# The second query operand filled by DMAs from the first, and the position table's spreads on another queue

### What does this kernel compute?

```python
q = (xn @ Wq).reshape(b, n, HEADS, DIM_HEAD).transpose(0, 2, 1, 3)
k, v = (kv[..., :DIM_HEAD], kv[..., DIM_HEAD:])      # one head, null key put in front
q = l2norm(q) * q_scale                              # layers 2 and 3
k = l2norm(k) * k_scale
sim = jnp.einsum('bhid,bjd->bhij', q, k) * SCALE
bias = rel_pos_bias(n, w0, b0, g0, w1, b1, g1, w2, b2, q.dtype)   # layer 1: an input
sim = jnp.where(causal, neg, sim + attn_bias)
out = jnp.einsum('bhij,bjd->bhid', jax.nn.softmax(sim, axis=-1), v)
x = x + ln(out.transpose(0, 2, 1, 3).reshape(b, n, HEADS * DIM_HEAD) @ Wout, g_out)
```

### Which lines change?

The ScalarE copy to `q_ones` is left out. A DMA on ScalarE's queue copies partitions 0 to 63 of `q_stack` into `q_ones` instead, one per group, issued one head after the group's place; TensorE waits for it before the first scores of the group, beside `q_ready`. The two spreads move to SyncE's queue, which has the bias loads, each with a semaphore of its own.

```diff
             def relative_bias(l):
-                sp.wait_ge(rel_bias_out, 32)
+                sp.wait_ge(rel_bias_out[l], 16)
                 sp.dma_start(bias[:, l], rel_bias[l].rearrange("h p c -> p h c")).then_inc(bias_in[l], 16)
...
             attention_bias(2)
+            sp.wait_ge(m_out_sb, 2)
+            sp.wait_ge(pool_consts, POOL_CONSTS)
+            spread_relative(0)
             sp.wait_ge(logits_ready, HEADS * BATCH * 2)
             attention_bias(3)
             sp.wait_ge(logits_ready, HEADS * BATCH * 3)
             relative_bias(0)
+            spread_relative(1)
             sp.wait_ge(logits_ready, HEADS * BATCH * 4)
             relative_bias(1)
...
-                act.copy(q_ones[0:DH, b, hs, :].rearrange("p h c -> p (h c)"), misc[g % 2][0:DH, :])
                 act.copy(q_stack[:, b, hs, :].rearrange("p h c -> p (h c)"), misc[g % 2][:]
                          ).then_inc(q_ready, 1)
+
+            def queries_ones(m, g):
+
+                act.wait_ge(q_ready, m.count(GROUPS, g + 1))
+                b, hs = m.c % BATCH, slice(GROUP * g, GROUP * (g + 1))
+                act.dma_start(q_ones[0:DH, b, hs, :].bitcast(F32), q_stack[0:DH, b, hs, :].bitcast(F32)
+                              ).then_inc(q_ones_in[g], 16)
...
                 for i, k, h in heads_of(s):
+                    if h == 0 and layer * STEPS + s >= 1:
+                        for g in at(HEADS - 1, earlier["queries_t"]):
+                            queries_ones(Step(layer, s), g)
+                    if m.exists():
+                        for g in at(h - 1, places["queries_t"]):
+                            queries_ones(m, g)
...
                 if h0 % GROUP == 0:
                     pe.wait_ge(q_ready, step.count(GROUPS, h0 // GROUP + 1))
+                    pe.wait_ge(q_ones_in[h0 // GROUP], 16 * step.count(1, 1))
```

More of the change, by code:

```diff
@@ L312, in build @@
             "ident_in", "x_in", "consts_in", "route_in", "expert_in", "mlp_in"))
-        attn_in, mask_in, rel_bias_out, out_done = (sem(n) for n in (
-            "attn_in", "mask_in", "rel_bias_out", "out_done"))
-        bias_in = [sem("bias_in0"), sem("bias_in1")]
+        attn_in, mask_in, out_done = (sem(n) for n in ("attn_in", "mask_in", "out_done"))
+        bias_in, rel_bias_out = ([sem(f"{n}{l}") for l in range(2)] for n in ("bias_in", "rel_bias_out"))
+        q_ones_in = [sem(f"q_ones_in{g}") for g in range(GROUPS)]
         pool_consts, tables_made, ones_made = (sem(n) for n in ("pool_consts", "tables_made", "ones_made"))
@@ L408, in attention_bias, with spread_relative @@
                              ).then_inc(bias_in[t % 2], 16)
+            def spread_relative(l):
+                skewed = bass.AP(m_bias, l * (SEQ + P) + P - 1, [[2 * (SEQ + P), HEADS], [-1, P], [1, SEQ]])
+                sp.dma_start(rel_bias[l], skewed).then_inc(rel_bias_out[l], 16)
             def relative_bias(l):
-                sp.wait_ge(rel_bias_out, 32)
+                sp.wait_ge(rel_bias_out[l], 16)
                 sp.dma_start(bias[:, l], rel_bias[l].rearrange("h p c -> p h c")).then_inc(bias_in[l], 16)
@@ L670, in _ @@
                 queries_t(first, g)
+            for g in range(GROUPS):
+                queries_ones(first, g)
             def step(layer, s):
-                places = SCALAR_AT_WIDE if lot(lots_of(s)[0])[1] == 1 else SCALAR_AT_NARROW
+                wide, was_wide = (lot(lots_of(max(j, 0))[0])[1] == 1 for j in (s, s - 1))
+                places = SCALAR_AT_WIDE if wide else SCALAR_AT_NARROW
+                earlier = SCALAR_AT_WIDE if was_wide else SCALAR_AT_NARROW
                 m, before = Step(layer, s + 1), Step(layer, s - 1)
                 for i, k, h in heads_of(s):
+                    if h == 0 and layer * STEPS + s >= 1:
[4 more added lines that the diff above has]
+                            queries_ones(m, g)
                     if k == lot(i)[0]:
@@ L693, in step @@
                         queries_t(m, g)
[L695 to L701, removed]
             for s in range(BEFORE_LOOP):
                 step(0, s)
-            spread_relative(0)
             for layer in range(LAYERS - 1):
@@ L707, in _ @@
                     step(layer, s)
-                    if (layer, s) == (0, 3):
-                        spread_relative(1)
             for s in range(BEFORE_LOOP, STEPS):
```

### What does the profiler show before the change?

One profiled execution on the slowest core, in us unless ns is written; L12 is line 12 of the kernel. 1 busy time (PEld: TensorE's weight loads), 2 busy tenths in 40 slices (PEclk: granted clock), 3 DMA queues, 4 the chain that ended last, 5 costly groups with the idle time before them and its releaser, 6 DMA issues.

```text
span 722.4 us, 13825 instructions
## 1 busy us (share of the span) xinstructions
PE 642.8 (89%) x4196; PEld 479.3 (66%) x4196; DVE 515.3 (71%) x1796; ACT 502.7 (70%) x1399; POOL 268.9 (37%) x294
## 2 busy tenths in 40 slices
PE   5886898889999999879889899999878889999996
PEld 5452776667776767657666676777655666676774
DVE  2868156767767767775877787867777878787764
ACT  1511556787778788676778779788668777868862
POOL 2473114233123132642653352441654365254100
PEclk9989689999999999986999999999999999999999
DMA  7700400999995101400000000000000000000000
GB/s 206 194 1 0 117 1 15 233 117 197 198 118 183 53 1 64 171 1 1 2 1 1 1 1 2 1 1 2 1 1 5 5 5 0 5 1 5 5 2 7
DMA packets 26903, 34.81 MB, mean 48 GB/s; under 512 B 4800, under 2 KB 15424, under 8 KB 26832
## 3 DMA queue, kind: packets, MB, share of 16 engines
q1 hardware_dynamic: 21552, 25.01, 10.9%
q10 hardware_dynamic: 5280, 8.93, 9.7%
HBM read 25.03 MB, written 8.91 MB: 47 GB/s over the span
## 4 chain that ended last, share of the span: by engine, by line
PE 55%; ACT 21%; issue 11%; DVE 11%; DMA 1%; ACTq 0%; SPq 0%; DVEq 0%; POOL 0%; POOLq 0%
PE bank L1115 45%; PE bank L1287 8%; ACT probs L642 6%; ACT q_ones L624 4%; ACT q_stack L625 4%; ACT probs_t L656 2%; DVE probs L950 2%; PE bank L1327 1%; ACT o_t L633 1%; DVE o_t L987 1%; ACT q_n L613 1%; DMA x_res<-in_x 1%; DVE values L896 1%; ACT xn_t L601 1%; DVE k_split L906 1%
## 5 line engine op out<-in xcount | busy, mean ns | idle before, releaser
L950 DVE CUSTOM_DVE_ANT_0 probs<-bank,bias,neg_null 128x128 f32<-128x128 f32 (+3 forms) x384 | 203.2, 548 | 122.5 <-PE bank L1115 114.6
L642 ACT ACTIVATE probs<-probs,neg_max 128x128 f32<-128x128 f32 (+3 forms) x384 | 217.3, 571 | 56.4 <-DVE neg_max L950 55.4
L656 ACT COPY probs_t<-bank 128x512 f32<-128x512 f32 (+2 forms) x216 | 111.9, 520 | 74.4 <-PE bank L1287 73.7
L1115 PE MATMUL bank<-keys,q_stack 128*128 128x128 f32 (+3 forms) x384 | 158.7, 424 | 0.0
L1287 PE MATMUL bank<-ident,probs 128*128 128x128 f32 x960 | 154.4, 276 | 2.1 <-ACT probs_t L656 1.8
L1115 PE MATMUL bank<-probs_t,values 128*64 128x256 f32 x960 | 126.2, 392 | 12.2 <-DVE o_t L987 7.9
L1287 PEld LDWEIGHTS bank<-ident,probs 128*128 128x128 f32 x960 | 117.0, 141 | 20.1 <-issue 3.0
L1115 PE MATMUL bank<-keys,q_ones 128*128 128x128 f32 (+3 forms) x384 | 122.4, 329 | 0.0
L504 POOL COPY r_b<-r_denom 128x512 f32<-128x512 f32 x48 | 29.5, 614 | 193.8 <-DVE null_w L979 193.8
L1115 PEld LDWEIGHTS bank<-keys,q_stack 128*128 128x128 f32 x384 | 76.4, 199 | 28.0 <-issue 24.6
L1115 PEld LDWEIGHTS bank<-probs_t,values 128*64 128x64 f32 x960 | 61.5, 137 | 50.0 <-issue 21.1
(11 more groups left out here) (151 smaller groups left out, 916.7 us busy)
## 6 DMA issues: line engine op xcount, KB each, us to landing
rel_bias<-m_bias ACTq DMA_DIRECT2D x2, 4096.0 KB, 46.3
bias<-rel_bias SPq DMA_DIRECT2D x2, 4096.0 KB, 14.8
bias<-in_attn_bias SPq DMA_DIRECT2D x1, 4096.0 KB, 35.6
bias<-in_attn_bias SPq DMA_DIRECT2D x1, 3072.0 KB, 29.1
bias<-in_attn_bias SPq DMA_DIRECT2D x1, 2048.0 KB, 9.7
w_q<-in_w_q SPq DMA_DIRECT2D x1, 1536.0 KB, 7.5
bias<-in_attn_bias SPq DMA_DIRECT2D x1, 1024.0 KB, 9.3
x_res<-in_x SPq DMA_DIRECT2D x2, 256.0 KB, 5.3
```

The costliest lines, as they stand in the source:

```text
L642: act.activation(probs[:, i % RING, cols], probs[:, i % RING, cols], ACT.Exp, bias=neg_max[:, s % BATCH, h:h + 1], scale=-1.0, accum_out=s ...
L656: act.copy(probs_t[:, i % T_RING, 0:n * w], probs_t_bank[i % 2][:, 0:n * w]).then_inc(copied_scalar, 1)
L950: dve.tensor_tensor_reduce(probs[:, i % RING, cols], scores_ps[i % 2][:, cols], part[:, h, :], -1.0, neg_null[:, s % BATCH, h:h + 1], ALU. ...
L1115: return pe.matmul(to, stationary, moving, start=start, stop=stop, skip_group_check=True)
```

### How long did it take before?

| | |
|---|---|
| median of 3 runs (lowest, highest) | 722.71 us (719.58, 723.1) |
| the profiled execution's own time | 724.23 us |
| its span in the trace | 722.4 us |
| mean granted TensorE clock | 0.964 |
| TensorE busy | 642.8 us (89%) |
| VectorE busy | 515.3 us (71%) |
| ScalarE busy | 502.7 us (70%) |
| copies to `q_ones` (line 624) | 96, 56.1 us, mean 584 ns |
| copies to `q_stack` (line 625) | 96, 56.8 us, mean 592 ns |
| chain that ended last: TensorE, ScalarE, VectorE | 55%, 21%, 11% |
| of it `q_ones` and `q_stack` copies | 4% and 4% |

### What did the forecast say?

TensorE, busy 89% of the span, was taken to wait for ScalarE's serial query copies at each step's end. From 722.7 us, minus 24 saved, plus 16 given back at boundaries: 714.7, about 715 us, range 697 to 733.

### Faster or slower?

New time over old: 1.0881, so slower.

With the change the kernel takes 785.33 us (median of 4 runs) against 721.72 us before: the ratio is 1.0881, 95% interval 1.0823 to 1.0939. One of the four runs took 811.93 us at a lower granted clock (0.804 against 0.924 to 0.926); ratios and intervals leave such runs out, so they need not equal the ratio of two medians. The profiled execution took 783.75 us, its span is 781.9 us. The prediction, 715 us with a range of 697 to 733, was for a faster kernel.

What follows compares the result with a forecast made beforehand.

Steps and rivals of the forecast that it cites:

- 24 us gross saved: End of each 16-head step: 96 ScalarE copies removed; 19.1 us of TensorE's copy waits plus 5 us of its input wait.
- 16 us given back at the boundaries: First scores of each step: DMA issued after the stack copy lands in 1.8 us, 0.7 us late over 23 boundaries.
- the slack that was claimed: Head groups 1 to 3 of each step: four heads or more of slack for the second operand's transfer; no loss counted.
- Nothing for the place of the spreads: First layer: moved spreads share DMA engines with the new transfers, but their results are needed much later; 0 us counted.
- contention as the way to a slower kernel: Step boundaries: landing of 3.5 us, scores 2.4 us late, 55 us lost, about 740 us; slower by over 0.5%: chance 0.26.

### Why was the prediction wrong?

The main cause: the second query operand, a ScalarE copy before, became a small DMA that TensorE must wait for at the first scores of every step, and two of those transfers ran beside a 4 MB spread of the position table. TensorE waited 57.4 us for these transfers, 16.7 and 16.9 us of it in the two steps beside a spread. With the spreads left out (the tables of layers 2 and 3 loaded from the first layer's bias input instead) the kernel took 746.8 us instead of 785.3, so their presence is worth 38.6 of the 63.6 us lost (34 by the ratios 1.0881 and 1.0413). The other 24 to 30 come from the landing at the first step and the ordinary boundaries between steps, and from ScalarE, which spent on issuing the transfers most of what it had saved on copying. No run had the transfers beside the spreads in their old place, so what their new place adds, apart from their presence, stays open.

**"24 us gross saved": the step that failed first.** The prediction counted as saved the 19.1 us in which TensorE waited for the copies of the transposed queries and 5 us of its wait for the next transposed input. It took two copies of 0.58 us in series, saw one go, and priced the DMA's issue at nothing on ScalarE. But copies overlap, a copy starting 0.46 to 0.48 us after the one ahead, and an issue takes 0.468 us of the same engine and waits for the copy it follows. At one boundary two groups took 1.90 us of ScalarE before and 1.76 us after. Busy time misled: it fell by 37.9 us, and the 96 issues, 68.5 us in all (0.47 us each as a rule, up to 4.7 beside a spread), are not in it. The waits for the copies did fall, from 19.1 to 4.4 us, but while TensorE stood at the transfers instead: with the spreads left out and the first group copied by ScalarE, these waits and the one for the next input were 36.9 us together, against 28.0 before. In layers 2 and 3, with no spread under way, the change made the kernel 10.4 us slower (448.2 us against 437.8), while TensorE waited 12.8 us for transfers; so 2.4 us were saved over 15 boundaries, where 24 us over 23 promise about 16. Part of the rest is a lower clock: TensorE's busy time there rose by 6.4 us.

The runs without spreads show both halves. Moving the issues to SyncE alone took 746.8 us to 728.9. With the first group copied by ScalarE, the same move took 738.2 us to 705.9, which is faster than the kernel before, though that one has the spreads; in the profiled executions 8.5 us of this gain lie in layers 2 and 3, where neither kernel has a spread under way. The saving existed, on an engine that did not also issue. The page "DMA: Bandwidth & Descriptors" of the Trainium skill, "Issuing engines are not separate DMA queues", says that the issue's time is usually small relative to the DMA itself; that agrees (0.47 against 2.3 us), but here the measure was the copy it replaced, which it equals.

**"16 us given back at the boundaries": about right, where no large DMA was under way.** The prediction expected a landing of about 1.8 us and a wait of 0.7 us at each boundary. The landing was 2.3 us at the median, and the twenty ordinary waits were 0.85 us each, 17.1 us in all. Only the first group was ever waited for; the other three had the slack that was claimed.

**"Nothing for the place of the spreads": the largest error.** The prediction reasoned that the spreads' results are needed much later, which is true and beside the point: the spreads hold the DMA engines while others need a small transfer at once. One transfer issued beside a spread took 18.4 us to land, eight times the usual. The prediction did name contention as the way to a slower kernel, but spread it evenly, a landing of 3.5 us and so 2.4 us lost at each of 23 boundaries; the wait was 17 us at two, 6.7 us at the first step, beside a bias load, and 0.85 us at the rest. Its own terms for that way, 55 us lost against 24 saved, come to 754 us and not to the 740 that it wrote. The evidence was at hand: a bias load of 3072 KB took 29.1 us beside a spread before; it takes 14.2 us now, with the spread behind it in the same queue, and 14.4 with no spread at all.

**The move of the spreads was not free by itself.** With the copies left on ScalarE and only the spreads moved, the kernel took 736.3 us, ratio 1.0237 (1.0111 to 1.0363). TensorE stood still for 6.1 and 3.9 us in the second spread without a wait that the profile shows, and packets of the program's own code moved during both stalls; late code is a possible reason, not a tested one, and the kernel before had such packets under its spreads and no such stall. Such costs need not add up: with the whole change TensorE waits for the transfer in the same stretches. Nor is the cost of a spread only the landing. With the spreads kept and the first group copied by ScalarE, no wait for a transfer was left, and the kernel still took 764.7 us in one run: ScalarE was held for up to 4.7 us in single issues, and TensorE stood still for another 6.3 us without a wait that the profile shows.

**The clock followed.** The granted clock of the profiled executions was 0.964 before, 0.926 after and 0.957 without the spreads. In the two stretches of 30 us in which TensorE stood waiting for some 17 us it was 0.72 and 0.79, a mean between the two levels of 1.2 and 2.4 GHz, and over the span the same 4196 matmuls took 658.1 us instead of 642.8; without the spreads they took 646.7. So some 11 us more of TensorE's busy time go with the spreads; 7 of them lie in the four steps around the two waits, the rest elsewhere, and no run separates the clock from the waits.

### What carries over to other kernels?

Price a copy by the distance to the next instruction's start, and its replacement by a DMA with the issue on the issuing engine's line: on a loaded engine the issue can cost as much as the copy, as it did here (0.47 us each), and it belongs on an idle queue. Let a small DMA carry only what has slack, since its landing took 2.3 us here as a rule and 18 to 22 beside a spread, and keep the piece needed first on the engine. Before putting a small transfer on the critical path, list every large DMA that can be under way at that moment, whatever queue it is on.

### What did the runs show of the hardware?

- A second queue gave a 128 KB transfer no quick passage past a 4 MB one: 18.4 us for a landing of 2.3. The transfer is 80 packets, 5 for each of the 16 DMA engines. Beside the first spread none of them moved for 12.8 us after the issue, while the spread moved 614, some 38 per engine, one each 0.33 us; then they moved within some 5 us. Beside the second spread the first came after 13.3 us. The page "DMA: Bandwidth & Descriptors" of the Trainium skill, "Queues, rings and completion order", says that an engine takes turns between its queues and drains typically 9 to 17 descriptors before it switches. If one of the trace's packets is one descriptor, one such turn is, by that page, an estimate of 3 to 6 us; the wait in the trace was longer, and no run shows what set it.
- The spread, read from 16 partitions, kept the DMA engines 92% busy at 102 to 105 GB/s, the small transfers included, where the bias load of the same size landed in 15.5 us against the spread's 56.2. The page "SBUF — State Buffer" of the Trainium skill, "Door 1: The DMA port swizzle", gives 104 GB/s measured for 16 partitions; the trace comes near it, with 98 GB/s for the spread alone from 155 to 167 us, and no run varied the partitions.
- An issue on ScalarE took 0.468 us alone and up to 4.7 us beside a spread, and no other instruction of that engine began meanwhile. The page "Perfetto Trace Analysis" of the Trainium skill, "DMA Instruction — HWDGE (DVE, Sync)", says that the profiled time includes waiting for a shared descriptor generator; the trace shows the longer issue, not what held it, and SyncE's own issue of the spread had ended 20 us before the first long one.
